# Where in a tile TensorE does layer 0 of a three-layer CIN: at seven groups, or all behind group 14's transposes

### What does this kernel compute?

```python
def _cin_forward(x, ws, bs):          # x: 1024 x 39 x 16
    prev = x
    for k in range(3):
        z = jnp.einsum('bmd,bhd->bdmh', x, prev).reshape(b, D, m * h)
        t = jnp.einsum('bdc,co->bdo', z, ws[k]) + bs[k]      # to 128 units
        t = jnp.transpose(t, (0, 2, 1))
        norm = jnp.sqrt(jnp.sum(t * t, axis=(-2, -1), keepdims=True))
        t = t / norm
        logit.append(t)
        prev = t
    return jnp.sum(jnp.concatenate(logit, axis=1), axis=-1)
```

### Which lines change?

The list of seven groups becomes one place: behind group 14's six matmuls and the transposes of the first quarter's totals, TensorE does all seven matmuls of layer 0 in a row. Operands, waits and the other engines' lists stay.

```diff
-LAYER0_AT = [10, 11, 12, 14, 15, 17, 19]
+LAYER0_AT = 14
...
-                        if n in LAYER0_AT and not last:
-                            layer0(i + 1, LAYER0_AT.index(n))
+                        if n == LAYER0_AT and not last:
+                            for j in range(K0):
+                                layer0(i + 1, j)
```

### What did one profiled run look like?

One profiled execution on the slowest core, in us unless ns is written; L12 is line 12 of the kernel. 1 busy time (PEld: TensorE's weight loads), 2 busy tenths in 40 slices (PEclk: granted clock), 3 DMA queues, 4 the chain that ended last, 5 costly groups with the idle time before them and its releaser, 6 DMA issues. The chain is left out here.

```text
span 2002.4 us, 33992 instructions
## 1 busy us (share of the span) xinstructions
PE 1962.2 (98%) x8516; PEld 1556.3 (78%) x8516; DVE 1723.0 (86%) x5941; ACT 1542.4 (77%) x5293; POOL 1634.2 (82%) x999
## 2 busy tenths in 40 slices
PE   4999999999999999999999999999999999999997
PEld 3777787777887777877778877778877788777786
DVE  4988898888988888988889888889888898888897
ACT  3877787777887777877778877778777788777786
POOL 3888888888878888888888888888888888888887
PEclk9999999999999999999999999999999999999998
DMA  8210111110111101111101111011111011110000
GB/s 217 56 42 16 29 42 42 40 38 6 42 42 40 41 19 26 42 42 40 38 7 42 42 40 41 21 24 42 42 41 39 5 42 42 41 41 5 4 5 2
DMA packets 56975, 73.62 MB, mean 37 GB/s; under 512 B 16953, under 2 KB 26794, under 8 KB 56778
## 3 DMA queue, kind: packets, MB, share of 16 engines
q1 hardware_dynamic: 54603, 70.60, 15.2%
q10 hardware_dynamic: 2175, 0.85, 0.2%
HBM read 69.86 MB, written 1.57 MB: 36 GB/s over the span
## 5 line engine op out<-in xcount | busy, mean ns | idle before, releaser
L443 ACT ACTIVATE products<-inner,xrow 128x128 f32<-128x128 f32 x4992 | 1421.5, 371 | 401.5 <-PE inner L765 396.8
L635 DVE SCALAR_TENSOR_TENSOR part<-inner,xrow,part 128x128 f32<-128x128 f32 x4608 | 1302.5, 345 | 179.0 <-PE inner L765 168.5
L763 PE MATMUL inner<-wh,ph 128*128 128x512 f32 (+1 forms) x2560 | 1090.4, 426 | 3.9 <-ACT ph L428 3.9
L353 POOL TENSOR_TENSOR wide<-wide,products 128x1024 f32<-128x1024 f32 (+1 forms) x384 | 886.2, 2308 | 196.4 <-ACT products L443 186.7
L764 PE MATMUL inner<-wl,ph 128*128 128x512 f32 (+1 forms) x2560 | 987.8, 386 | 0.0
L765 PE MATMUL inner<-wh,pl 128*128 128x512 f32 (+1 forms) x2560 | 987.8, 386 | 0.0
L763 PEld LDWEIGHTS inner<-wh,ph 128*128 128x128 f32 x2560 | 481.5, 188 | 144.8 <-DVE part L635 36.9
L764 PEld LDWEIGHTS inner<-wl,ph 128*128 128x128 f32 x2560 | 482.2, 188 | 133.5 <-issue 52.2
L765 PEld LDWEIGHTS inner<-wh,pl 128*128 128x128 f32 x2560 | 480.9, 188 | 93.2
L353 POOL TENSOR_TENSOR wide<-products 128x1024 f32<-128x1024 f32 x128 | 306.4, 2394 | 105.4 <-ACT products L443 105.2
L708 PE MATMUL acc<-x,w0s 117*128 117x512 f32 (+1 forms) x448 | 230.5, 597 | 21.4 <-DVE x L322 21.4
(11 more groups left out here) (38 smaller groups left out, 536.5 us busy)
## 6 DMA issues: line engine op xcount, KB each, us to landing
x<-x SPq DMA_DIRECT2D x62, 546.0 KB
x<-x SPq DMA_DIRECT2D x31, 468.0 KB
xa<-x SPq DMA_DIRECT2D x31, 234.0 KB
xrow<-xr SPq DMA_DIRECT2D x64, 78.0 KB, 2.0
ws<-w SPq DMA_DIRECT2D x8, 512.0 KB, 11.8
out<-outb SPq DMA_DIRECT2D x96, 16.0 KB, 1.4
x<-x SPq DMA_DIRECT2D x3, 312.0 KB
ws<-w SPq DMA_DIRECT2D x2, 448.0 KB, 15.2
```

What stands on the lines that cost most here:

```text
L353: nc.gpsimd.tensor_tensor(wide[:, 0:n], before, product_pair(v, q)[:, 0:n], ALU.add).then_inc(adds, 1)
L443: ins = nc.scalar.activation(products[:, n % PRODUCT_SLOTS, cols], inner[POOL][n % ODD_SLOTS][:, cols], ACT.Copy, scale=xrow[layer - 1][:, ...
L635: ins = nc.vector.scalar_tensor_tensor(to, source, scalar, sum_, ALU.mult, ALU.add)
L763: nc.tensor.matmul(to, ph[k][:, rows], high, start=True, stop=False)
```

### What were the times without the change?

| what | value |
|---|---|
| time, median of 3 runs | 2003.52 us (2002.73 to 2004.74) |
| profiled execution, its own time | 2004.24 us, span 2002.4 us |
| PE busy | 1962.2 us, 98% |
| DVE busy | 1723.0 us, 86% |
| ACT busy | 1542.4 us, 77% |
| POOL busy | 1634.2 us, 82% |
| granted TensorE clock, mean | 0.996 of full speed |
| ACT idle ahead of its multiplies (L443) | 401.5 us, 396.8 of it for PE's inner sums |
| PE idle ahead of the transposes (L733) | 6.6 us, 5.7 of it for POOL's total |

### What did the forecast say?

TensorE was taken as the bound, its work unchanged; 31 tiles x 2.45 us of waiting for POOL's total add 76 us to 2003.5, about 2079 us. The range allowed waits of 1.8 to 2.9 us a tile and some idle time given back.

### Faster or slower?

New time over old: 1.0585, so slower.

The change makes the kernel slower: 2120.72 us (median of 4 runs, 2119.0 to 2123.05) against 2003.59 us, a ratio of 1.0585 with a 95% interval of 1.0567 to 1.0603. In the profiled executions the span grew from 2002.4 to 2118.4 us, by 116.0 us.

The account below looks back on a forecast made before the run.

Parts of the forecast that it names:

- TensorE is the bound and the seven layer 0 matmuls need the same work together: TensorE's matmuls run without a gap; the seven, 0.87 us each, cost 6.1 us a tile before and after the change.
- TensorE comes to the transposes 2.6 us earlier and waits 2.4 to 2.5 us for POOL: Group 14: TensorE arrives at 914.9 instead of 917.50, but POOL's total still ends at 917.31, so TensorE stands idle.
- The way to the other side: POOL's total is ready about 2.6 us earlier in most tiles than in the one read; time stays 2003 us.
- VectorE and ScalarE catch up behind the hole: Both run dry for some 8 us, but need 1.15 us a group under TensorE's 1.37, so they catch up.
- the time then is 31 x 2.45 = 76 us more, 2079 us: Whole kernel: 31 tiles each lose 2.45 us to TensorE's wait for POOL, raising 2003.5 to about 2079 us.
- The sum by the wait alone: One of seven back in group 12: wait 0.86 us shorter, 1.54 us a tile, 2051 us if the clock holds.

### Why the prediction missed the size

**The main cause.** The change takes three layer 0 matmuls away from ahead of group 14's transposes. They were filling the time until GpSimd (POOL) had its total of the first quarter ready. Now TensorE stands idle for 2.0 us in each tile, and in 24 of 31 tiles its clock is then granted at half (1.2 of 2.4 GHz) for 3.4 us. By the length of a tile before and after (61.1 us, then 63.52 us with the clock kept and 65.17 us with the clock fallen) the wait and the new order cost 2.42 us in each tile and the clock 1.65 us more in those 24: 30 x 2.42 + 24 x 1.65 = 112 us of the 116 us by which the span grew, with 4 us in the first tile. With the seven matmuls still together but ahead of the transposes, the kernel took 2012.76 us, with no wait; with POOL's three layer 0 products of each tile cut to 8 of 512 columns and the order of the change kept, 2010.6 us. Both kept the mean clock of 0.996.

**That TensorE is the bound and the seven layer 0 matmuls need the same work together: right.** Put in a row ahead of the transposes, without a wait and at full clock, they take 6.01 us from their first start to that of the transposes behind them; the forecast was 6.1. Bunching leaves at most a small cost: the two kernels that bunch without a wait are 0.3 to 0.4% slower than the kernel before, by 0.15 to 0.18 us a tile and 1 to 4 us in the first tile. What makes up these was not tested.

**That TensorE comes to the transposes 2.6 us earlier and waits 2.4 to 2.5 us for POOL: right in its mechanism, the wait a little shorter.** It was forecast from POOL's unbroken work in the first quarter. Each of the 31 tiles waits: TensorE's idle time is 1.96 to 2.07 us, between the starts of the two transposes some 2.3 us pass instead of 0.1, and the length of a tile shows 2.42 us; what the rest of that is made of was not tested. The way to the other side, that POOL's total is ready 2.6 us earlier in most tiles, did not come. POOL was the engine to look at although TensorE was 98% busy: it did three layer 0 products of 1.3 us each in that quarter, which just fitted. The Trainium skill, GPSIMD Engine Reference, section "Engine selection", rates GpSimd about 2 times slower than VectorE for elementwise work on two inputs; the trace agrees for the multiply in question, at 1298 ns on POOL and 681 ns on VectorE for 117x512, a factor of 1.9.

**That VectorE and ScalarE catch up behind the hole: right.** VectorE's idle time before its multiply-adds grew from 179.0 to 261.2 us, ScalarE's before its multiplies from 401.5 to 452.3 us, and TensorE stood for VectorE's multiply-adds in the whole run only some 2 us, for ScalarE's multiplies not at all.

**That the time then is 31 x 2.45 = 76 us more, 2079 us: wrong.** The step that failed is the one that let the seven behind the wait cost the same 6.1 us as before. The sum had no term for TensorE's clock, whose mean was 0.996 in the kernel before. There TensorE never stood in the middle of a tile from the second tile on, but the same trace has a sign at the start of the first tile, where TensorE waits 3.89 us for ScalarE (timeline of TensorE, then stretches: the stretch, its length, busy time of PE, its weight loads, DVE, ACT and POOL, the granted clock, then DMA share and GB/s):

```profile
35.46 0.76 PE L763 MATMUL inner<-wh,ph 128*128 128x512 f32 x1 [3.89 <-ACT ph L428]
36.02 0.63 PE L764 MATMUL inner<-wl,ph 128*128 128x512 f32 x1
36.45 0.63 PE L765 MATMUL inner<-wh,pl 128*128 128x512 f32 x1
```

```profile
35.46:39.40 3.94, 3.94 (x9) 3.10 (x10) 1.70 (x6) 2.08 (x6) 3.94 (x3) 0.51 0.89 246
39.40:42.80 3.40, 3.40 (x16) 2.75 (x15) 2.70 (x10) 2.63 (x10) 1.23 (x1) 1.00 0.79 244
```

Behind that wait the matmuls start 0.43 us apart at half clock. It is longer than the forecast wait, so it gave a warning and no price. The missing term is 24 x 1.65 = 40 us, and it put the time beyond the range, which went up to a wait of 2.9 us a tile (31 x 2.9 = 90 us, about 2093 us). With none ahead of the wait and the seven spread behind it, one or two to a group, the kernel took 2119.81 us at a clock of 0.975: the fall follows the pause and does not need the run of float32 matmuls. With one of the seven put back ahead of the wait, the pause was about 1.15 us and the clock stayed at 1.00 from the second tile on, and the kernel took 2054.29 us in a single run. The sum by the wait alone, 31 x 1.54 = 48 us, is near the 50 us measured, in part by luck: 30 tiles cost 45 us, and the first, with a pause of 2.04 us and a fallen clock, 5 us.

The Trainium skill, TensorE: Matmul & The Clock Gate, section "What's actually happening", says that the array's clock has two states, 1.2 and 2.4 GHz, that the lower one is the default, and that activity releases it. The rows agree: in the tile whose pause ends 905.94 us into the run after the change, the granted clock was 1.00 up to the end of the pause, 0.50 for the next 3.4 us, then 1.00 again while TensorE worked on.

**What stays open.** Which pauses lower the clock. The trace ties it to their place in time and not to their length: six of the seven tiles that kept it follow each other at every fifth tile, with pauses as long as the others'. After the change the stretches at half clock begin 64.85 us apart, or twice that where a tile is passed over, while a tile with a fallen clock takes 65.17 us. So from one tile to the next the fall comes 0.3 us earlier against the end of the wait, from 1.2 us behind it to 0.1 us ahead of it, and then one tile is passed over. With the seven spread behind the wait the spacing is the same, and 26 of 31 tiles are hit. What sets this spacing the runs don't show, nor how long between 1.15 and 2.0 us a pause has to be.

### What carries over to other kernels?

Work of the busiest engine that stands ahead of one of its waits may be hiding that wait: before moving it behind, look up when the releaser of the wait ends, and by what it is bound itself. Here filler ahead of the wait costs 0.4% and the same filler behind it 5.9%. When a pause of TensorE is to be priced, add to its length a term for a lowered clock behind it; here a pause of 2.0 us cost 2.42 us, and 1.65 us more in about four of five cases.

### What did the runs show of the hardware that was not expected?

A pause of 2.0 us in a stream of matmuls that had run at the full clock for the rest of the tile was followed by half the clock over 3.4 us, in 24 of 31 cases; one of about 1.15 us left the clock at 1.00 in 30 of 30. At half clock a 128x512 matmul of the split operands takes 0.43 us from start to start instead of 0.23.
